# Causal mask added in PSUM by VectorE, shorter norm arithmetic, a split last quad and new engine orders in an attention and FFN kernel

## The diff under test

- The mask was one more matmul into each masked fill (identity columns against a masked-keys tile). Now VectorE adds a 128x16 mask tile to the masked columns in PSUM ahead of the maximum.
- The norm arithmetic: a Heron step in place of the Newton step, fewer operations; the norms of the last two groups of x are one.
- GpSimd waits for the own rows' norm before its first weight split, and scales the query bias in VectorE's stead.
- The requests of x wait for less: the first right behind the key weight.
- The last quad's `attended` is three pieces: all heads of the first half, then two heads of the second half each.
- Dummy transposes: four groups (16, 10, 8, 8) in place of two of 16, two of the four near the end. The final matmuls signal VectorE per block.
- All order strings are new.

```diff
-WARM_MORE = 16
+WARM_MORE = [16, 10, 8, 8]
+ATTENDED = [(n, p) for n in range(QUADS - 1) for p in range(2)] + [(QUADS - 1, p) for p in range(3)]
-PE_ORDER = ("oiqquixxuuuxxqSSSxxSqSSxxtSSmSSuu...
-            "VVVpppVarVVVpVpVVVVVwVVVzrfappzf")
+PE_ORDER = ("oiqqiuuxuxuxxSqqSSxxSSxStSumuSSxS...
+            "VwVVrpprVaVVVpVVVpVVVVVVzifaairppzf")
-ACT_ORDER = (... "HEsHEcCHcECHEHCCCEHEEHHEEHHEHEHEHEEHHEECHECCCCHsHccFCCCCCCaaCCEEHHEHsccEHEHEaHEEHHEEHEHHEEHkHDwsccza"
-             "Dz")
+ACT_ORDER = (... "sccEECHHECHCCCEEHCHEHEEHHECHEHECECCEECHEEHEHHHHsHccFCCCCCCaCaEHwEEHcsHcEHEaHEEHHEEHHEHEHEEHkHDcczsaa"
+             "Dz")
...
-            sp.wait_ge(first_loaded[0], 16)
             load_rows(0)
-            sp.wait_ge(first_loaded[2], 16)
+            sp.wait_ge(first_loaded[1], 16)
             load_rows(1)
...
-            sp.wait_ge(x_loaded[0], 16)
+            sp.wait_ge(first_loaded[3], 16)
             load_rows(2)
             load_rows(3)
...
+                    if k == 0:
+                        pool.wait_ge(h_done, 1)
                     pool.wait_ge(first_hi_done, k + 1)
...
-                if is_diagonal(v, f):
-                    if v == 0:
-                        pe.wait_ge(mask_done, 1)
-                    dst, cols = masked_cols(v, f)
-                    eye = ident_step[:, :].unsqueeze(1).broadcast_to([P, cols, STEP])
-                    mm = pe.matmul(dst, keys_masked[:, :], eye, start=False, stop=True)
                 mm.then_inc(scored, 1)
...
                 if k == 0:
                     link(dve.reciprocal(rstd, std))
-                    link(dve.tensor_tensor(shift, rstd, rstd, ALU.mult))
-                    link(dve.scalar_tensor_tensor(shift, moments[:, :, 1], LN_EPS, shift, ALU.add, ALU.mult))
-                    link(dve.tensor_scalar(shift, shift, -0.5, 1.5, ALU.mult, ALU.add))
-                    link(dve.tensor_tensor(rstd, rstd, shift, ALU.mult))
+                    link(dve.scalar_tensor_tensor(shift, moments[:, :, 1], LN_EPS, rstd, ALU.add, ALU.mult))
+                    link(dve.tensor_tensor(shift, shift, std, ALU.add))
+                    link(dve.reciprocal(rstd, shift))
...
             def maximum(v, f, k):
                 dve.wait_ge(scored, fill_no(v, f) + 1)
+                if is_diagonal(v, f) and k == 0:
+                    if v == 0:
+                        dve.wait_ge(mask_done, 1)
+                    cols = masked_cols(v, f)
+                    added = mask[:, :].unsqueeze(1)
+                    if len(cols.shape) == 4:
+                        added = added.unsqueeze(1)
+                    link(dve.tensor_tensor(cols, cols, added.broadcast_to(cols.shape), ALU.add))
```

More of the change, by code:

```diff
@@ L27 @@
 GROUPS = KT // GROUP
+NORMS = 4
 SCALE = float(P) ** -0.5
@@ L98 @@
 FIRST_WEIGHTS = 4
-PE_KINDS = {"i": [(k,) for k in range(2)], "o": [("own",)], "x": ALL_GROUPS, "q": ALL_PAIRS, "u": KEYED, "S": ALL_FILLS, "t": ALL_UNITS, "m": ALL_UNITS,
-            "V": ALL_FILLS, "r": ALL_UNITS, "a": ALL_PAIRS, "p": PROJECTED, "w": [("weight",)], "z": ROW_TILES, "f": ROW_TILES}
-ACT_KINDS = {"d": [(k,) for k in range(GROUPS + 1)], "G": WEIGHTS[:FIRST_WEIGHTS], "h": [(g,) for g in range(GROUPS)],
+PE_KINDS = {"i": [(k,) for k in range(len(WARM_MORE))], "o": [("own",)], "x": ALL_GROUPS, "q": ALL_PAIRS, "u": KEYED, "S": ALL_FILLS, "t": ALL_UNITS, "m": ALL_UNITS,
+            "V": ALL_FILLS, "r": ALL_UNITS, "a": ATTENDED, "p": PROJECTED, "w": [("weight",)], "z": ROW_TILES, "f": ROW_TILES}
+ACT_KINDS = {"d": [(k,) for k in range(NORMS)], "G": WEIGHTS[:FIRST_WEIGHTS], "h": [(g,) for g in range(GROUPS)],
              "o": [("own",)], "x": ALL_GROUPS, "q": ALL_PAIRS, "u": KEYED, "s": ALL_UNITS, "C": ALL_FILLS, "E": ALL_FILLS, "H": ALL_FILLS,
-             "c": [(v, c) for v in range(UNITS) for c in range(DC)], "a": ALL_PAIRS, "w": [("weight",)], "D": ROW_TILES, "z": ROW_TILES,
+             "c": [(v, c) for v in range(UNITS) for c in range(DC)], "a": ATTENDED, "w": [("weight",)], "D": ROW_TILES, "z": ROW_TILES,
              "k": [("root",)], "j": [("exponential",)], "F": [("load",)]}
-DVE_KINDS = {"n": [(k,) for k in range(GROUPS + 1)], "l": [(k,) for k in range(GROUPS + 1)], "o": [("own",)], "x": ALL_GROUPS,
+DVE_KINDS = {"n": [(k,) for k in range(GROUPS + 1)], "l": [(k,) for k in range(NORMS)], "o": [("own",)], "x": ALL_GROUPS,
              "q": ALL_PAIRS, "u": KEYED,
@@ L110 @@
              "L": ALL_FILLS, "c": [(v, c) for v in range(UNITS) for c in range(DC)], "r": ALL_UNITS,
-             "a": ALL_PAIRS, "p": PROJECTED, "e": [(k,) for k in range(FP8_STEPS + 1)], "y": [("mask",)], "w": [("weight",)],
+             "a": ATTENDED, "p": PROJECTED, "e": [(k,) for k in range(FP8_STEPS + 1)], "y": [("mask",)], "w": [("weight",)],
              "Z": [(r, k) for r in range(HALVES) for k in range(ROW_STEPS)],
@@ L114 @@
 POOL_KINDS = {"W": WEIGHTS, "h": [(g,) for g in range(GROUPS)], "b": [("residual",)]}
-PE_ORDER = ("oiqquixxuuuxxqSSSxxSqSSxxtSSmSSuuSSSSSSSSVVuuVtSmVVSSSSrVtSSVVVVVVmVSSSSSSVVVVVSSraaSSSppVtVmpVVVpqq"
-            "VuVrVuVVVVVuuVVSSSSSStSSSSmVVVSrSSSaaSppSppSqqSVuuVtuVumVVSrSSSSVVVtVVVVVVVmVSSSSSVVSSrSSSSaaSSVtVmp"
-            "VVVpppVarVVVpVpVVVVVwVVVzrfappzf")
-ACT_ORDER = ("dGGoGGqdquhdxdxuuhuxxdjqhChCCxCxqCxxCCCEEHCHCEHECHCEHCCCCuCCuuuCEEHHcEsHcCEEHCCCHEEHEECCHHEHEEHEHHEH"
-             "EECECECCCCHHHHcHscCCaaCCCEEHHEHsccEqHqEHuEEHHEEHHuEEHHEEHHuuCCCCCCCCCCEEHHEsHccCEEHCHCCaaCCCqqCuuuuE"
-             "HEsHEcCHcECHEHCCCEHEEHHEEHHEHEHEHEEHHEECHECCCCHsHccFCCCCCCaaCCEEHHEHsccEHEHEaHEEHHEEHEHHEEHkHDwsccza"
-             "Dz")
@@ L124 @@
[L124 to L128, removed]
+PE_ORDER = ("oiqqiuuxuxuxxSqqSSxxSSxStSumuSSxSSSSVSSSSSVVuuVtVSmSrSSVSSStVVVVVSSSVSVmVVVVVSSraaVSppSppSqqSuuSVuuV"
+            "tVmVSSSrVSSVSVtSSVVVVSmSVVVVVVSSSraaSSppVpSpqSquSVtuVuumVVSrSSSSVStVVVSVVSSSmSVVVVVVVSSSSSSSaaVtVpmp"
+            "VwVVrpprVaVVVpVVVpVVVVVVzifaairppzf")
@@ new lines @@
+ACT_ORDER = ("dGGoGGqqduuhdxuxhuxxdjqhChxCCqxCxCCCEEHHCxCEEHCHCCCEHCCCuCuCuusccCEHCEHCCECHEEHHCEHCEHEEHHEEHHCCCEEH"
+             "CHEHEEHEEHHsccHCCaaCCCqqCuuCuusccEEHHECHEHCCCCEEHHEEHHCCEHCEHEEHHECECHEEHEEHHHsccHCCCaaCCqCqCuCuuuEH"
+             "sccEECHHECHCCCEEHCHEHEEHHECHEHECECCEECHEEHEHHHHsHccFCCCCCCaCaEHwEEHcsHcEHEaHEEHHEEHHEHEHEEHkHDcczsaa"
+             "Dz")
+DVE_ORDER = ("nlonqqlynuulxunxunxxlMqMMMMxMMMqxxtMMBBBMBMLxMLMLMMLBMLMMMMMMMuuuutccMBMrMBLMMMLMBMBBBLMLLMtBLBBLBBL"
+             "LMMLLMBBMLBLBBLBBLLLccLMrMaaMppMMppMMqqMMMuuuutBBBBccMLLMrMLMMLMMMBBBBBLLMMLLMtBLBBLBLLMBMBBLBBLLLLc"
+             "McLMMraaMMMpppMpMqMMqMutuuBuBBLBMrccMMLLMMMMMLBBMtBLBLBLBMLLBLBMLBMMBBMBBBLLLLLLLMccMMeMMeeMMeMMMeea"
+             "eaetepBpBBLBwLrcpcprLLBBBBaLBBLLpLLBLBBpLLZZZLZRZRZRZRZRZccfaarppZZZZRZRZRZRZRZf")
@@ L131, in in_order @@
+POOL_ORDER = ("WWWWhWWbhWhWWhWWWWWWWWWWWWWWWWWWWWWWW")
 def in_order(kinds, order):
@@ L150, with attention_ffn @@
 assert [s for s in ACT_STEPS if s in SPLIT_NO] == list(SPLIT_NO)
-def attention_ffn(nc, x, x_own, columns, key_no, w_q, w_k_t, w_v, w_v_last, w_o, b_o, w_ffn, out):
+def attention_ffn(nc, x, x_own, columns, row_no, w_q, w_k_t, w_v, w_v_last, w_o, b_o, w_ffn, out):
     with ExitStack() as ctx:
@@ L195, in attention_ffn @@
         base = sb("base", [P, COLS])
-        keys_masked = sb("keys_masked", [P, P], F32R)
+        mask = sb("mask", [P, STEP])
         sum_row = sb("sum_row", [P, COLS])
@@ L203, in attention_ffn @@
         unused = sb("unused", [P, 1])
-        ident_step = sb("ident_step", [P, STEP], F32R)
         column = sb("column", [P, HEADS + 1])
@@ L309, in filled, with end_bank @@
             eng.wait_ge(bank_filled, SHARED_NO[step] + 1)
-        def end_bank(r):
-            return score[:, r, :]
+        def end_bank(b):
+            return score[:, b, 0:DM]
         def quant_bank(r):
@@ L323, in head_part @@
                 return part_[:, 2 * p:2 * p + 2, :]
-            return part_[:, :, p * P:(p + 1) * P]
+            if p == 0:
+                return part_[:, :, 0:P]
+            return part_[:, 2 * p - 2:2 * p, P:OWN]
         def pieces(n, p):
@@ L330, in pieces @@
                 return [(2 * p + i, slice(0, OWN), i * OWN) for i in range(2)]
-            return [(e, slice(p * P, (p + 1) * P), e * P) for e in range(QUAD)]
+            if p == 0:
+                return [(e, slice(0, P), e * P) for e in range(QUAD)]
+            return [(2 * p - 2 + i, slice(P, OWN), i * P) for i in range(2)]
         def seg_cols(bank, seg):
@@ L351, in masked_cols @@
             if len(segs) == 1:
-                return heads[:, :, 0:STEP], QUAD
+                return heads[:, :, 0:STEP]
             at = segs[0][3]
-            return heads[:, :, 0:2 * at].rearrange("p h (s w) -> p h s w", s=2)[:, :, :, 0:STEP], 2 * QUAD
+            return heads[:, :, 0:2 * at].rearrange("p h (s w) -> p h s w", s=2)[:, :, :, 0:STEP]
         def logit_cols(v, f):
@@ L373, in norm_rows, with norm_tiles, norm_steps @@
```

(85 more changed lines are left out.)

## The computation

```python
B, T, D = 1, 2048, 256          # 16 heads of 128
h = layernorm(x)
q = h @ w_q + b_q ; k = h @ w_k + b_k ; v = h @ w_v + b_v
logits = einsum('bthd,bThd->bhtT', q, k) * 128 ** -0.5
logits = logits - 1e10 * (1.0 - (i >= j))      # causal
attn = einsum('bhtT,bThd->bthd', softmax(logits), v)
x = x + attn.reshape(B, T, 2048) @ w_o + b_o
# then per 128-element block fp8 quantise/dequantise of layernorm(x) and of the weight
x = x + qdq(layernorm(x)) @ qdq(w_ffn).T
```

## Where the time went without the edit

| | before |
|---|---|
| median of 3 runs | 318.87 us (318.38 to 319.72) |
| profiled execution, its own time | 320.05 us |
| its span, slowest core (core 7) | 318.4 us |
| spans of the 8 cores | 311.3 to 318.4 us |
| granted TensorE clock, core 7 | 0.961 |
| PE busy | 293.3 us, 92% |
| DVE busy | 227.3 us, 71% |
| ACT busy | 171.3 us, 54% |
| POOL busy | 86.1 us, 27% |

### One profiled run, no edit

How to read it: one execution, slowest core, us unless ns; L and a number is a source line. 1 busy time by engine, 2 the same in 40 slices (tenths; PEclk the granted TensorE clock), 3 DMA queues, 4 the chain that set the end, 5 groups by cost and what they waited for, 6 DMA issues and landing times.

```text
span 318.4 us, 6386 instructions; the slowest of 8 cores (311.3 to 318.4 us)
## 1 busy us (share of the span) xinstructions
PE 293.3 (92%) x1811; PEld 267.3 (84%) x1811; DVE 227.3 (71%) x501; ACT 171.3 (54%) x325; POOL 86.1 (27%) x86
## 2 busy tenths in 40 slices
PE   7767999899999999999999999999999998998832
PEld 7757988799988899988898899998888997888731
DVE  3588789848998456799447856499686859995263
ACT  3276956645976452479336723397566327663200
POOL 1529979723000007072400066000000080400000
PEclk9797999999999999999999999999999999999675
DMA  5872122313000001122200013000000011000000
GB/s 145 220 156 68 30 75 65 78 57 102 0 0 2 1 3 33 35 66 67 81 21 2 0 36 115 20 1 1 2 0 20 16 37 33 0 3 1 16 2 16
DMA packets 10643, 12.95 MB, mean 41 GB/s; under 512 B 880, under 2 KB 8048, under 8 KB 10608
## 3 DMA queue, kind: packets, MB, share of 16 engines
q1 hardware_dynamic: 10336, 12.27, 14.3%
q10 hardware_dynamic: 272, 0.26, 0.3%
HBM read 12.26 MB, written 0.26 MB: 39 GB/s over the span
## 4 chain that ended last, share of the span: by engine, by line
PE 86%; DVE 6%; issue 4%; ACT 2%; DMA 1%; DVEq 0%; ACTq 0%
PE product L505 32%; PE score L505 31%; PE shared L505 15%; PE max_rows L604 1%; PE shared L593 1%; PE shared L634 1%; DMA y<-x_own 1%; PE score L585 1%; PE score L695 1%; PE product L529 1%; DVE logits L905 1%; ACT c_hi L820 1%; DVE logits L885 1%; DVE y L1023 1%; DVE ht_lo L871 0%
## 5 line engine op out<-in xcount | busy, mean ns | idle before, releaser
L795 ACT ACTIVATE logits<-score 128x512 f32<-128x512 f32 (+1 forms) x72 | 40.8, 573 | 55.1 <-DVE largest L979 43.3
L505 PE MATMUL score<-u_hi,ht_hi 128*128 128x512 f32 (+3 forms) x192 | 66.5, 347 | 1.4 <-ACT logits L795 1.4
L505 PE MATMUL product<-p_hi,h_hi 128*128 128x512 f32 (+3 forms) x192 | 66.0, 344 | 0.4 <-DVE c_lo L871 0.4
L505 PE MATMUL score<-u_lo,ht_hi 128*128 128x512 f32 (+3 forms) x192 | 65.2, 340 | 0.0
L505 PE MATMUL product<-p_lo,h_hi 128*128 128x512 f32 (+3 forms) x192 | 65.2, 339 | 0.0
L505 PE MATMUL score<-u_hi,ht_lo 128*128 128x512 f32 (+3 forms) x192 | 65.1, 340 | 0.0
L505 PE MATMUL product<-p_hi,h_lo 128*128 128x512 f32 (+3 forms) x192 | 65.1, 340 | 0.0
L979 DVE TENSOR_TENSOR largest<-score,largest 128x512 f32<-128x512 f32 (+7 forms) x88 | 45.7, 520 | 20.5 <-PE score L585 9.8
L998 DVE TENSOR_TENSOR p_lo<-logits,p_hi 128x512 fp32r<-128x512 f32 (+1 forms) x72 | 50.0, 711 | 8.1 <-ACT p_hi L806 7.8
L799 ACT ACTIVATE logits<-logits 128x512 f32<-128x512 f32 (+1 forms) x72 | 41.8, 601 | 24.6 <-DVE logits L993 24.5
L993 DVE TENSOR_TENSOR logits<-logits,max_rows 128x512 f32<-128x512 f32 (+3 forms) x96 | 45.9, 522 | 8.0 <-PE max_rows L604 8.0
(11 more groups left out here) (141 smaller groups left out, 487.8 us busy)
## 6 DMA issues: line engine op xcount, KB each, us to landing
logits<-x SPq DMA_DIRECT2D x4, 512.0 KB, 5.7
raw<-w_v SPq DMA_DIRECT2D x8, 256.0 KB, 3.8
raw<-w_o SPq DMA_DIRECT2D x8, 256.0 KB, 2.7
raw<-w_q SPq DMA_DIRECT2D x6, 256.0 KB, 3.6
raw<-w_k_t SPq DMA_DIRECT2D x6, 256.0 KB, 2.8
base<-w_v_last SPq DMA_DIRECT2D x4, 256.0 KB, 3.4
logits<-w_q SPq DMA_DIRECT2D x2, 256.0 KB, 5.0
logits<-w_k_t SPq DMA_DIRECT2D x2, 256.0 KB, 5.2
```

The lines of the kernel that those rows point to most:

```text
L505: mm = pe.matmul(dst, lhs[a], rhs[b], start=start and i == 0, stop=stop and i == 2)
L795: act.activation(logit_cols(v, f), score_bank(v, f)[:, 0:fill_width(v, f)], ACT.Copy).then_inc(copied, 1)
```

## Expected

The prediction took TensorE, busy 92% of the span, to bound the kernel. Mask 7, opening 3 and end 2.5 us sum to 12.5 us, giving 306.5 us; allowing for new waits it expected 307.5 us, between 302.5 and 314.

## Timing with the edit

Run time went down by 2.8%.

The changed kernel takes 310.06 us (309.87 to 310.73, four runs) against 319.3 us before: a ratio of 0.972, with a 95% interval of 0.969 to 0.975, or about 9 us less. The prediction was 307.5 us, between 302.5 and 314.

A forecast was written before the change was run, and what follows sets the result against it.

The forecast's parts named there:

- TensorE bounds the kernel: Whole kernel: TensorE is busy 92% of the span, idle almost only in the opening and after the last weighted matmul.
- The mask, 7 us of 10.8: Middle: 72 mask matmuls at 0.15 us leave TensorE's queue, up to 10.8 us, of which 7 us are taken as gain.
- mostly keeps up: Middle: VectorE absorbs 72 mask additions, at most 30 us on 227 us busy, some 84% of about 307 us.
- The feared way: Middle: VectorE's additions starve the score banks, some 15 us become TensorE waits, giving 323 us; chance of slower 0.03.
- The opening, 3 us: Opening: GpSimd's wait gives about 1.9 us, two dropped operations 0.5, plus fewer norm steps and earlier x; 3 us in all.
- The end, 2.5 us: End: earlier copies give 0.5 to 1 us, split overlaps head copies, dummies may hold clock (2.4 us, half a chance); together 2.5.

## Looking back

### Why the prediction was right, and where its steps missed

**The outcome and its main cause.** The kernel went from 319.3 to 310.06 us. On the slowest cores of the two profiles the gain falls in three stages: 3.3 us up to the first score, 2.5 us from there to the last weighted matmul, 3.8 us behind it. No single part makes it. Two parts are shown by taking them back one at a time: with the mask put back as a matmul of TensorE the changed kernel takes 312.45 us (2.4 more), and without the last 16 dummy transposes 312.23 us (2.2 more, at the edge of its interval). The larger part of the gain, about 5.9 us, is there without the mask's move: new orders of the steps, the dummies, and cores that now start their scores within 1.0 us of each other and not within 4.1. The mask's move pays only together with the rest of the change; that the new orders are what it needs is likely but was not run by itself: moved alone, it made the kernel before 0.6% slower (interval 0.2 to 0.9%).

**"TensorE bounds the kernel": right.** The prediction took TensorE's busy 92% as the limit. It is busy 93% of the span after, and a matmul taken out of its queue is felt as long as no wait takes its place.

**The mask, 7 us of 10.8: the step that missed.** The prediction multiplied 72 masked fills by 0.15 us, the time from the start of one mask matmul to the next matmul's, and took 7 us of the 10.8. The trace shows 40 additions, five fills in each of eight units; 72 is the number of all fills. The price of one was double as well: 0.15 us between two starts, but 3.0 us of TensorE's busy time for 40, or 0.075 us each. So 3.0 us left the engine, and 2.4 us of them are seen in the time. That VectorE "mostly keeps up" with its additions held only in the changed kernel: TensorE's idle time in the middle was 1.6 us before, 5.6 us with the mask alone moved, 1.7 us in the changed kernel. The feared way, VectorE's additions turning into waits, was real: it cost about 4 us in the old orders and 0.7 us in the changed kernel (1.0 us of idle time with the mask as a matmul, 1.7 us without), not the 15 that the prediction's counter-case gave it. The additions took 10.7 us and not 30.

**The opening, 3 us: the stage came out at 3.3, and partly by luck.** The prediction gave 1.9 us to GpSimd's wait, as VectorE's two own-row operations took 2.70 us beside GpSimd's weight split, 0.5 us to two dropped operations, of which the own rows' norm has only one (0.27 us), and the rest to fewer norm steps and earlier rows of x. It did not name what moved 1.4 of the 3.3 us into the middle, a query product that now stands behind the first scores. That the split and VectorE's operations do hinder each other is shown inside one run of the kernel before. On core 0 the split began at 7.93 us, behind them:

```profile
7.14 0.73 DVE L905 TENSOR_SCALAR logits<-y,logits 128x256 f32<-128x256 f32 x2
```

and on core 7 it began at 7.31 us, with them, and they took 2.70 us. The Trainium skill, "Trainium Architecture — The Big Picture", section "What this means for kernel authors", says of VectorE's and GpSimd's shared SBUF port pair that "it's an exclusive lock (not a bandwidth split)"; the two durations agree with that. But ending the meeting did not bring the first scores forward. With GpSimd's part alone in the kernel before, the transposes of every core's own rows started by 8.5 us, yet the first scores started at 29.6 to 33.3 us (28.5 to 32.7 before) and the time was not clearly different (ratio 0.997, 0.993 to 1.001): the first query product needs the splits, and these now stood behind the load of the columns. Nor was it the shorter norms or the earlier rows of x: with both put back in the changed kernel, the first scores stay at 27.1 to 28.2 us. What is left for the remaining 1.9 us is mostly the order of the steps. That follows by exclusion and was not run by itself, and the joint norm of the last two groups of x and the second group of dummies, 10 in place of 16, were not taken apart from it. The opening also hands on a loss: TensorE's granted clock is 0.50 from 20 to 28 us on core 1 of the changed kernel, and its first score matmul takes 0.77 us,

```profile
28.27 0.77 PE L524 MATMUL score<-u_hi,ht_hi 128*128 128x512 f32 x1
```

where core 7 of the kernel before, at a granted clock of 1.00, had

```profile
31.58 0.40 PE L505 MATMUL score<-u_hi,ht_hi 128*128 128x512 f32 x1
```

**The end, 2.5 us: right in its mechanism, too small for the slowest core.** The prediction said that the clock had fallen before the last quad's 24 matmuls of the value weight, that the dummy transposes might hold it (2.4 us, half a chance), and that copies ahead of the sum row give 0.5 to 1 us. The end of the slowest core went from 21.7 to 17.8 us, that of the median core from 18.8 to 17.8. Without the last 16 dummies six cores keep their 17.8 us, and two fall to a clock of 0.50 and take 20.2 and 20.8 us. So the new order, the split of the last quad and the earlier signals of the final matmuls, which were not taken apart, give about 1 us on most cores. The dummies give some 2.4 to 3 us on the cores that need them, and as the time is that of the slowest of eight, nearly all of it counts.

**The sum.** 7 + 3 + 2.5 = 12.5 us was forecast, about 9.2 came: 2.4 for the mask in place of 7, 3.8 at the end in place of 2.5, the rest in the opening and the orders. The range held the time although its largest term was three times too large: the end gave more than its term, and the opening's came out for reasons of which the prediction had not named all.

### What to carry to other kernels

Count how often an operation runs in the trace's own rows before multiplying by it, and price a short matmul by the engine's busy time with and without it, not by the gap to its successor. Work moved from the engine that bounds to its neighbour may pay only once the order leaves the neighbour room: the same move was 2.4 us of gain in the changed kernel and 0.6% of loss in the kernel before. Where the metric is the slowest of several cores, look at the spans of all of them first: a cure for a state that strikes two cores in eight can be worth as much as one for work that all of them do.

### What the runs showed of the hardware

- TensorE's clock in the end of the program is not a property of the code alone: with the same kernel (no dummies at the end) six cores kept the full 2.4 GHz through the last quad's matmuls and two were granted 1.2 GHz, 0.50 in the rows, after the idle time behind the last weighted matmul. With eight dummies in that idle time and eight behind these matmuls all eight cores of the profiled run kept it.
- VectorE's addition of the mask in PSUM, 128 columns wide, takes 295 ns on average in the changed kernel:

```profile
L990 DVE TENSOR_TENSOR score<-score,mask 128x128 f32<-128x128 f32 x24 | 7.1, 295 | 3.8 <-PE score L524 3.7
```

  The Trainium skill, "VectorE: DVE Perf Modes", section "The TRN2 errata — SBUF-src ops pay a fixed extra latency per instruction", has (N + 151) / 0.96 ns for an fp32 `tensor_tensor` addition of N elements, found exact there at 512 and 2048. An estimate from it for 128 is 291 ns; the row is 1.4% above it.
- Even the tiny bias product of 16 columns (0.18 us on core 7 of the kernel before) took 0.96 us on core 0, where GpSimd's split ran beside it:

```profile
9.51 0.96 DVE L924 TENSOR_SCALAR bq_col<-column 128x16 f32<-128x16 f32 x1 [1.64 <-ACT own_t_hi L735]
```

  On core 1 of the kernel before, where the split began at 6.50 us, two operations of VectorE on only two columns took over 1 us each (0.16 to 0.17 us on core 7, where the split began behind them):

```profile
6.75 1.05 DVE L902 TENSOR_SCALAR logits<-logits 128x2 f32<-128x2 f32 x1
7.90 1.10 DVE L903 TENSOR_TENSOR logits<-logits 128x2 f32<-128x2 f32 x1
```
